# GpSimd's additions on W2 in pieces of 256 columns, in a four-block sequence model

**Profile.** The page is one execution under the profiler, slowest core; times in us unless marked ns, Lnnn a source line. Parts: engine busy times, 40 slices in busy tenths (PEclk is TensorE's granted clock), DMA queues, the critical chain, the costliest instruction groups (busy, mean ns, idle before and its releaser), DMA issues.

```text
span 98.0 us, 1579 instructions; the slowest of 8 cores (93.8 to 98.0 us)
## 1 busy us (share of the span) xinstructions
PE 79.7 (81%) x544; PEld 72.1 (74%) x544; DVE 61.8 (63%) x192; ACT 45.9 (47%) x122; POOL 30.8 (31%) x35
## 2 busy tenths in 40 slices
PE   6287999796166699999389689999699999999930
PEld 2077989676056599999279568989699888999920
DVE  0841486559998921368976984828779733567441
ACT  6963998837005406679679004154331324312530
POOL 7600004025944999201902811204700220020000
PEclk9999999999975556999999999999999999999997
DMA  1799999999999800000000000000000000001001
GB/s 19 125 209 273 275 292 179 220 329 305 317 355 331 368 20 0 0 0 7 0 0 0 0 0 0 0 7 3 0 0 0 0 0 7 0 0 54 0 0 54
DMA packets 3161, 9.18 MB, mean 94 GB/s; under 512 B 457, under 2 KB 1490, under 8 KB 2642
## 3 DMA queue, kind: packets, MB, share of 16 engines
q1 hardware_dynamic: 3154, 9.09, 31.7%
HBM read 8.83 MB, written 0.26 MB: 93 GB/s over the span
## 4 chain that ended last, share of the span: by engine, by line
PE 41%; DVE 29%; DMA 12%; SPq 6%; issue 4%; ACT 4%; POOL 1%; DVEq 0%
PE bank L493 12%; DMA rows_sb<-in_rows 12%; PE bank L505 7%; PE bank L406 6%; SPq L237 4%; DVE x_tok L897 4%; PE bank L447 3%; PE bank L381 3%; DVE routing L926 2%; DVE routing L928 2%; DVE one_less_gates L952 2%; PE bank L480 2%; DVE k_state L992 2%; PE bank L337 1%; PE bank L295 1%
## 5 line engine op out<-in xcount | busy, mean ns | idle before, releaser
L713 ACT ACTIVATE expert_hidden<-bank,vectors_sb 128x128 f32<-128x128 f32 x42 | 13.1, 372 | 7.0 <-PE bank L381 6.7
L381 PE MATMUL bank<-gelu_h,weights_sb 128*128 128x128 f32 x84 | 14.2, 307 | 2.4 <-ACT expert_hidden L713 2.4
L493 PE MATMUL bank<-x_turned,weights_sb 128*128 128x128 f32 x128 | 16.0, 276 | 0.0
L493 PEld LDWEIGHTS bank<-x_turned,weights_sb 128*128 128x128 f32 x128 | 15.5, 192 | 0.4 <-ACT x_turned L653 0.2
L406 PE MATMUL bank<-weights_sb,expert_hidden 128*128 128x128 f32 x80 | 13.6, 308 | 2.1 <-DVE mixture L962 2.1
L381 PEld LDWEIGHTS bank<-gelu_h,weights_sb 128*128 128x128 f32 x84 | 12.6, 216 | 3.2 <-ACT expert_hidden L713 2.9
L406 PEld LDWEIGHTS bank<-weights_sb,expert_hidden 128*128 128x128 f32 x80 | 12.1, 219 | 2.8 <-issue 1.5
L1199 POOL TENSOR_TENSOR ln_rstd<-ln_rstd,neg_half 128x1 f32<-128x1 f32 x7 | 3.9, 561 | 26.8 <-DVE ln_rstd L893 26.8
L1214 POOL TENSOR_TENSOR w_sums<-weights_sb 128x1024 f32<-128x1024 f32 x4 | 9.6, 2400 | 2.1 <-DMA weights_sb<-in_weights 2.0
L279 PEld LDWEIGHTS bank<-x_turned,weights_sb 128*128 128x128 f32 x32 | 6.2, 292 | 4.7 <-DMA x_turned<-in_x_t 4.0
L741 ACT ACTIVATE expert_hidden<-bank 128x128 f32<-128x128 f32 x16 | 4.3, 276 | 10.9 <-PE bank L493 10.8
(11 more groups left out here) (153 smaller groups left out, 134.8 us busy)
## 6 DMA issues: line engine op xcount, KB each, us to landing
weights_sb<-in_weights SPq DMA_DIRECT2D x4, 1024.0 KB, 21.3
weights_sb<-in_weights SPq DMA_DIRECT2D x2, 768.0 KB, 13.3
weights_sb<-in_weights SPq DMA_DIRECT2D x2, 512.0 KB, 9.5
weights_sb<-in_weights SPq DMA_DIRECT2D x1, 384.0 KB, 17.6
consts_sb<-in_consts SPq DMA_DIRECT2D x1, 268.0 KB, 6.6
weights_sb<-in_weights SPq DMA_DIRECT2D x1, 264.0 KB, 10.1
rows_sb<-in_rows SPq DMA_DIRECT2D x1, 260.0 KB, 13.2
weights_sb<-in_weights SPq DMA_DIRECT2D x2, 128.0 KB, 3.9
```

What stands on the lines that cost most here:

```text
L381: pe.matmul(first_bank[n][:, 0:P], w[:, col:col + P], h_gelu[h][:], start=True, stop=True).then_inc(hid_z[h].sem, 1)
L493: last = pe.matmul(in_ring(h, j)[:, g * P:(g + 1) * P], w[:, col:col + P], x3_t[h][:, kt, :], start=kt == 0, stop=kt == CT - 1)
L713: act.activation(hid[h][:, t, :], first_bank[h * NT + t][:, 0:P], ACT.Gelu, bias=b).then_inc(hid_ready[h].sem, 1)
```

**Timings so far.**

- time, median of 3 runs: 97.05 us (97.02 to 98.62)
- span of the profiled execution, slowest core (core 1): 98.0 us
- spans of the 8 cores in it: 93.8 to 98.0 us
- TensorE matmul busy: 79.7 us, 81%
- VectorE busy: 61.8 us, 63%
- ScalarE busy: 45.9 us, 47%
- GpSimd busy: 30.8 us, 31%, 35 instructions
- butterflies on GpSimd, L1214, `w_sums` (4 of 6): 9.6 us, mean 2400 ns
- low splits on GpSimd, L1218 (4): 5.3 us, mean 1341 ns

**Computes.**

```python
x = layernorm(x + L0_attn(x))     # gates, then a linear recurrence over time
x = layernorm(x + L0_ffn(x))      # 8 experts, top 2 by a router, shared expert, core product
x = layernorm(x + L1_attn(x))     # decayed linear attention, 16 heads
x = layernorm(x + L1_ffn(x))
# L1_ffn, with D = 256 and H = 1024:
hidden = silu(x @ W1.T) * (x @ W3.T)
hidden = fwht(hidden)             # Walsh-Hadamard transform over the 1024 hidden columns, / sqrt(1024)
out = hidden @ W2.T
```

**Patch.** The two butterfly operations of each step are done in 8 operations of 256 columns (4 additions, 4 subtractions), and each of the 4 low splits in two. What waits for them counts the larger number of signals. The order of GpSimd's program changes in one place: `x1_plus_bias(0)` is now ahead of step 1.

```diff
+HAD_PARTS = 8
@@ TensorE, hadamard(q)
-                pe.wait_ge(w2_low.sem, w2_low.nth(q))
+                pe.wait_ge(w2_low.sem, w2_low.nth(q * (HAD_PIECE // D) + HAD_PIECE // D - 1))
@@ ScalarE, split_high(q)
-                    act.wait_ge(butterfly.sem, butterfly.nth(2 * HAD_STEPS - 1))
+                    act.wait_ge(butterfly.sem, butterfly.nth(HAD_PARTS * HAD_STEPS - 1))
@@ GpSimd
-            def butterflies(step, minus):
+            def butterflies(step, lo, hi):
...
-                    pool.wait_ge(butterfly.sem, butterfly.nth(2 * step - 1))
-                pool.tensor_tensor(dst[:, :, minus, :], src[:, :, 0, :], src[:, :, 1, :], ALU.subtract if minus else ALU.add).then_inc(butterfly.sem, 1)
+                    pool.wait_ge(butterfly.sem, butterfly.nth(HAD_PARTS * step - 1))
+                for n in range(lo, hi):
+                    minus, part = divmod(n, HAD_PARTS // 2)
+                    g, m = divmod(part * D, span)
+                    pool.tensor_tensor(dst[:, g, minus, m:m + D], src[:, g, 0, m:m + D], src[:, g, 1, m:m + D], ALU.subtract if minus else ALU.add)\
+                        .then_inc(butterfly.sem, 1)
 
             def split_low(q):
                 pool.wait_ge(w2_high.sem, w2_high.nth(q))
-                pool.tensor_tensor(w2_parts[1][:, piece(q)], w2_sums[:, piece(q)], w2_parts[0][:, piece(q)], ALU.subtract).then_inc(w2_low.sem, 1)
+                for lo in range(q * HAD_PIECE, (q + 1) * HAD_PIECE, D):
+                    pool.tensor_tensor(w2_parts[1][:, lo:lo + D], w2_sums[:, lo:lo + D], w2_parts[0][:, lo:lo + D], ALU.subtract).then_inc(w2_low.sem, 1)
@@ GpSimd's program
-            butterflies(0, 0)
-            butterflies(0, 1)
+            butterflies(0, 0, 8)
             rstd(0, 1)
-            butterflies(1, 0)
             x1_plus_bias(0)
+            butterflies(1, 0, 4)
             x1_plus_bias(1)
-            butterflies(1, 1)
-            butterflies(2, 0)
+            butterflies(1, 4, 8)
+            butterflies(2, 0, 4)
             rstd(1, 0)
-            butterflies(2, 1)
+            butterflies(2, 4, 8)
```

**Effect.** The edit saved 4.4% of the run time.

The changed kernel takes 93.30 us (median of 4 runs, 92.83 to 94.44) against 97.75 us for the kernel before in the same sessions (97.02 to 98.62): ratio 0.9555, 95% interval 0.948 to 0.963, so 4.5% faster. The profiled execution took 92.97 us; the spans of its cores are 89.3 to 91.2 us, where those of before are 93.8 to 98.0 us. The median core moved from 94.75 to 90.2 us, so the gain is not one of the slowest core alone.

A forecast was written before the change was run, and what follows sets the result against it. Until about 50 us TensorE idles while VectorE, held up by GpSimd's butterflies, does routing and layer norms. Gains of 0.5, 1.5, 1.6, 0.3 and 0.4 make 4.3 us, less 1.3 leaves 3.0: 94.0 us, range 92.0 to 96.0.

The forecast's parts named there:

- The mechanism: VectorE and GpSimd exclude each other for some operations; a blocked VectorE operation then waits for one 256-column piece, not four.
- The pessimistic way: Between pieces GpSimd retakes the memory first, operations stay blocked for whole steps: about 99 us; slower by over 2% given 0.05.
- the mis-sized term: Step 0: VectorE still meets a piece at nearly every small operation, so about 0.5 us gained.
- The loss of 3.5 us: VectorE time lost in step 0 before the change, most of it expected to be lost again in smaller parts.
- 1.5 us for the gates' complement: VectorE operation at 31.37 us, ending with a 1024-column butterfly: 1.5 us gained.
- 1.6 for the first x_tok: x_tok at 46.83 us, ending with a 1024-column butterfly: 1.6 us gained; TensorE stands idle 1.82 us before its turn.
- 0.4 for the second: x_tok at 68.04 us, which waits for a 512-column split: about 0.4 us gained.
- The term of 0.3 us around the scans: The scans and q_k around 54 us: about 0.3 us gained.
- The deduction of 1.3 us: TensorE's own work and its data's arrival take back about 1.3 of the 4.3 us gained.
- TensorE's clock: Until about 50 us TensorE idles during VectorE's routing chain and layer norms, and falls to half clock in places; no separate gain.

**Why the prediction was right, and which of its terms were not.**

The main cause of the gain: many VectorE operations on SBUF cannot run while a GpSimd addition that reads SBUF is under way, they wait until it ends, and the change made each such wait the length of 256 columns (about 0.7 us) instead of 1024 (2.4 us). The forecast said so and put 94.0 us on it; 93.30 us were measured, 4.5% less than before.

- **The mechanism held.** With the last butterfly put back to 1024 columns alone, the normalization x_tok next to it went from 0.73 back to 2.35 us; with 512 columns it took 1.27 us. This is what the Trainium skill states in "SBUF — State Buffer", section "Who interferes with whom": the port pair that VectorE and GpSimd share is an exclusive lock held for a whole instruction, wanted by VectorE for its two-port modes and for two inputs in SBUF. By that rule, the rest of the trace agrees too: reductions of 0.15 to 0.16 us and operations that read one input from PSUM kept their time beside GpSimd.
- **That the cut, not the new order, is the cause** is shown by two runs. With the old order and the pieces the kernel took 92.67 us, ratio 0.953; with the new order and wide operations 95.99 us, ratio 0.986.
- **The pessimistic way**, that GpSimd takes the memory again between two pieces before VectorE can, did not happen. In the runs with pieces a waiting VectorE operation ended soon after one piece, and the eight pieces of step 0 took 5.5 to 6.0 us altogether.
- **Step 0 was the mis-sized term.** The forecast was that VectorE "still meets a piece at nearly every small operation", so that only 0.5 us of the waits in step 0 would be saved. On core 3, whose mean clock was 0.99 in both profiles, the routing was finished 1.50 us earlier, of which 0.23 us came from step 0 starting earlier, so the cut gave 1.27 us there; with step 0 alone back in wide operations the median core (the middle of the eight spans) lost 1.6 us. The loss of 3.5 us that the forecast gave for step 0 before was too small as well: the two operations of core 1 lasted 2.31 and 2.07 us instead of 0.17 and 0.23, 4.0 us more. The reductions, the reciprocals and the operations on a single column never wait, and a piece passes beside them; and a meeting costs only what is left of a piece, 0.2 to 0.5 us in most rows.
- **Three terms were sized well:** 1.5 us for the gates' complement (2.29 to 0.67 us, 1.62 measured), 1.6 for the first x_tok (2.35 to 0.73, 1.62 measured), 0.4 for the second (1.34 to 0.80, 0.54 measured). The term of 0.3 us around the scans came out as 0.55, all of it in q_k (1.00 to 0.45) and none in the scans k_state, which took 1.76 us before and 1.78 after.
- **The deduction of 1.3 us had the right size by luck, and the wrong reason.** It was put down to TensorE and the arrival of data. On core 3 the gain shrank by 0.90 us because the routing of the second half, now 3.1 us earlier, ran into step 2 on GpSimd (0.66 and 0.64 us for operations of 0.23 and 0.17), and by 0.47 us because the operation behind x_tok met the next piece (0.69 instead of 0.22 us); what ScalarE and then VectorE do for q and k behind it starts 3.37 us earlier, where x_tok had ended 3.84 us earlier. Both are VectorE waits, 1.37 us together. TensorE took nothing back on that core: the last combination of the first half's experts ended at 38.96 us before and at 35.84 after, the same 3.12 us that the gates had gained.
- **Sum on core 3:** 1.50 up to the gates, 1.62 - 0.90 + 1.62 - 0.47 + 0.55 + 0.54 behind them, 4.46 us in all; the second x_tok ended 4.43 us earlier, and the span fell by 4.5. The forecast was 3.0 us, from terms that add up to 4.3 less 1.3, so what it lacked is mainly in step 0.
- **TensorE's clock was named only as a symptom** in the forecast. With the last butterfly wide alone, seven of eight cores fell to 1.2 GHz (granted clock 0.50) after TensorE had waited 1.82 to 2.87 us for x_tok, and the kernel's two fastest runs took 94.91 and 95.96 us, 2.2 and 3.3 us more than with all pieces on the same chip; where the clock held, only 0.6 us were lost on that stretch. In the kernel before, the same fall on four cores cost at most 0.34 us there. The rows show a part of the reason: with the clock up, the scans k_state waited behind a 512-column split (1.76 us on core 3), and with it down they ran ahead of the split (0.73 us on core 0). That the clock relief is not the main cause of the 4.5% is shown by cores 3 and 5: from 24 to 58 us their clock stood at full speed before and after, and their spans fell by 4.5 us each. The relief is no full one either, as between 24 and 36 us the clock fell on six cores before and still on four after.

The shares found on the median core by putting single parts back (1.6 us for step 0, 2.15 for the second half of step 2, 1.35 for the low splits), and the 1.45 us of the new order alone, add up to more than the 4.55 us of the median core, since a wait moved elsewhere meets other operations, and the clock comes in. They are prices of each part, not a division of the gain.

**What to carry to other kernels.**

Look in the timeline for small VectorE operations that last as long as a GpSimd operation beside them and end with it: their busy time is a wait, and the cut of the GpSimd operation shortens it even if GpSimd gets slower by a few microseconds. Cut down to where a piece costs little more than its columns (here 0.69 us for 256 against 2.35 us for 1024) and keep in mind that each further VectorE operation may meet a piece of its own, so that operations cut only in half can gain nearly nothing (two of 512 columns: 2.50 us of VectorE waits and work against 2.57). Where only one wait hurts, a short GpSimd operation moved ahead of the long one is worth as much at that place as the cut.

**What the runs showed of the hardware that was not expected.**

- TensorE's idle time in front of the transposes of x_tok goes with its clock, but does not settle it alone. In the changed kernel it was 0.20 to 1.31 us, and no core's clock fell there; with pieces of 512 columns it was 0.73 to 1.01 us, and the clock fell on two of eight cores. At 1.82 to 1.99 us (in three kernels) it fell on some cores and not on others; at 2.69 to 2.87 us it fell on all five. The 24 products behind it then took 3.71 to 5.19 us instead of 2.94.
- Whether a fall of the clock costs anything depends on what else is late. With the 24 products at 4.35 us instead of 2.94, the stretch from the second layer norm's statistics to the second x_tok took 22.89 us on core 6 of the kernel before, against 22.78 on core 3 with the clock up. With the splits cut and only the last butterfly wide it took 23.08 us on such a core (core 2) against 21.74 with the clock up (core 0).
- A VectorE operation on 128x8 elements waits as long as one on 128x256: 2.33 us of wait and work for one that takes 0.23 us alone. One on 128x1 elements took 0.14 to 0.21 us in the middle of the pieces. Why the single column passes was not tried here.
